# Every second quad takes its head pairs in the other order, and the maximum pass runs eight steps ahead in place of six

### What is the reference?

```python
x = x + _L0_attn_a_ref(_layernorm(x), ...)   # a memory layer
x = x + _L0_ffn_ref(_layernorm(x), ...)      # 16 experts, top 4
x = x + _L0_attn_b_ref(_layernorm(x), ...)   # attention 1, rotary
x = x + _L0_ffn_ref(_layernorm(x), ...)
x = x + _L1_attn_a_ref(_layernorm(x), ...)   # attention 2, four levels
x = x + _L1_ffn_ref(_layernorm(x), ...)      # 8 experts, top 2
x = x + _L1_attn_b_ref(_layernorm(x), ...)   # a recurrent layer
x = x + _L1_ffn_ref(_layernorm(x), ...)

def _mha(x, w_in, b_in, w_out, b_out):       # one level of attention 2
    ...
    scores = jnp.einsum('bhqd,bhkd->bhqk', q, k) / jnp.sqrt(jnp.asarray(hd, x.dtype))
    attn = jax.nn.softmax(scores, axis=-1)
    out = jnp.einsum('bhqk,bhkd->bhqd', attn, v)
```

### What was edited?

The lists of steps are built with the pairs of groups in the order 0, 1, 1, 0, 0, 1, 1, 0 over the quads in place of 0, 1, 0, 1, 0, 1, 0, 1. The maximum products begin at slot -8 in place of -6, and each stands two slots earlier against the contexts (step t + 11 in slot t). Two slots are added at the front, and the last two slots that held a maximum product hold none. The number of products, reductions and exponentials is the same.

```diff
-AHEAD = 6
+AHEAD = 8
...
         for first in range(0, len(blocks), by_quad):
-            for pair in range(2):
+            for pair in (0, 1) if first // by_quad % 2 == 0 else (1, 0):
                 for n in range(first, first + by_quad, per_step):
```

### What does the profiler show before the change?

How to read it: one execution, slowest core, us unless ns; L and a number is a source line. 1 busy time by engine, 2 the same in 40 slices (tenths; PEclk the granted TensorE clock), 3 DMA queues, 4 the chain that set the end, 5 groups by cost and what they waited for, 6 DMA issues and landing times. The chain is left out here.

```text
span 556.1 us, 6487 instructions; the slowest of 8 cores (548.7 to 556.1 us)
## 1 busy us (share of the span) xinstructions
PE 469.2 (84%) x2143; PEld 278.2 (50%) x2143; DVE 331.9 (60%) x622; ACT 290.2 (52%) x478; POOL 174.6 (31%) x153
## 2 busy tenths in 40 slices
PE   4837969887999997999696999999977898867797
PEld 2426537653523323578464754333334666534586
DVE  4581368936657721587254547566116899784576
ACT  3244536552366763555345667567533665533565
POOL 1660248952000000386300000000004889470075
PEclk9869689999579998999997569999997999996999
DMA  4630006210000000160200000000036653100043
GB/s 128 202 122 0 0 24 169 38 39 0 0 1 0 2 0 1 23 196 12 91 1 1 1 1 1 0 1 0 2 87 234 152 106 84 63 1 1 1 115 68
DMA packets 13681, 27.33 MB, mean 49 GB/s; under 512 B 1824, under 2 KB 4520, under 8 KB 13520
## 3 DMA queue, kind: packets, MB, share of 16 engines
q1 hardware_dynamic: 13648, 26.91, 17.9%
HBM read 26.69 MB, written 0.22 MB: 48 GB/s over the span
## 5 line engine op out<-in xcount | busy, mean ns | idle before, releaser
L1318 DVE TENSOR_REDUCE peak<-ps 128x1 f32<-128x512 f32 (+3 forms) x152 | 96.8, 678 | 59.7 <-PE ps L1061 59.6
L528 POOL TENSOR_TENSOR hl<-hw,hh 128x512 fp32r<-128x512 f32 (+1 forms) x76 | 105.3, 1406 | 47.8 <-ACT hh L430 47.8
L1229 ACT ACTIVATE probs<-ps 128x1024 f32<-128x1024 f32 (+1 forms) x76 | 76.5, 1012 | 42.8 <-PE ps L1095 41.9
L1114 PE MATMUL ps<-probs,spread 128*32 128x512 f32 (+3 forms) x384 | 85.0, 549 | 1.4 <-issue 1.3
L264 POOL TENSOR_TENSOR w_lo<-raw_weights,w_hi 128x768 fp32r<-128x768 f32 x13 | 23.8, 1836 | 161.6 <-DVE w_hi L251 160.4
L430 ACT ACTIVATE hh<-hw 128x512 fp32r<-128x512 f32 (+1 forms) x80 | 45.7, 571 | 47.5 <-DVE hw L493 46.3
L493 DVE TENSOR_TENSOR hw<-hw,row_ring 128x512 f32<-128x512 f32 (+1 forms) x60 | 60.1, 1002 | 3.7 <-DMA row_ring<-expert_rows 1.7
L1061 PE MATMUL ps<-keys,queries 32*128 32x512 f32 (+3 forms) x192 | 54.8, 465 | 3.8 <-DVE peak L1318 3.6
L481 DVE TENSOR_TENSOR hw<-sg,u_ps 128x512 f32<-128x512 f32 (+1 forms) x80 | 48.2, 607 | 10.5 <-PE u_ps L364 5.7
L410 ACT ACTIVATE sg<-g_ps 128x512 f32<-128x512 f32 (+1 forms) x80 | 42.2, 530 | 12.4 <-PE g_ps L364 11.5
L1095 PEld LDWEIGHTS ps<-queries,keys 32*128 32x128 f32 (+1 forms) x192 | 19.0, 217 | 57.3 <-issue 37.4
(11 more groups left out here) (280 smaller groups left out, 787.2 us busy)
## 6 DMA issues: line engine op xcount, KB each, us to landing
row_ring<-expert_rows SPq DMA_DIRECT2D x37, 256.0 KB, 4.3
raw_weights<-in_mlp SPq DMA_DIRECT2D x20, 384.0 KB, 8.4
row_ring<-expert_rows SPq DMA_DIRECT2D x17, 128.0 KB, 4.4
mats_levels<-in_mats_levels SPq DMA_DIRECT2D x1, 1216.0 KB, 6.4
mats_mixing<-in_mats_mixing SPq DMA_DIRECT2D x1, 832.0 KB, 4.6
mats_first<-in_mats_first SPq DMA_DIRECT2D x1, 768.0 KB, 5.1
row_ring<-expert_rows SPq DMA_DIRECT2D x3, 192.0 KB, 3.5
picked_bf<-in_picks SPq DMA_DIRECT2D x1, 512.0 KB, 10.8
```

What stands on the lines that cost most here:

```text
L528: pool.tensor_tensor(hl[:, slot, :], hw[:, slot, :], hh[:, slot, :].bitcast(F32), ALU.subtract).then_inc(sig("h_lo").sem, 1)
L1114: last = pe.matmul(ps[group * ROWS:(group + 1) * ROWS, CONTEXT + bank.number % 2, at:at + level.seq], values, probs[0:level.tile, step % R ...
L1229: act.activation(probs[0:tile, step % RINGS, :, 0:used], ps[0:tile, at:at + 2, 0:used], ACT.Exp, scale=SOFTMAX_SCALE).then_inc(sig("probs" ...
L1318: dve.tensor_reduce(to, of, AX.X, ALU.max).then_inc(sig("peak_found").sem, 1)
```

### How long did it take before?

| | |
|---|---|
| time, median of 3 | 559.24 us |
| the profiled execution | 557.86 us, span of its slowest core 556.1 us (548.7 to 556.1 over 8 cores) |
| busy share of the span | TensorE 84%, VectorE 60%, ScalarE 52%, GpSimd 31% |
| granted TensorE clock, attention 1 | 0.75 in 132 to 146 us, 0.52 in 146 to 160, 1.00 in 170 to 210 |
| granted TensorE clock, attention 2 | 0.50 in 300 to 320 us, 0.74 in 320 to 340, 1.00 in 340 to 360 |
| VectorE waits for the maximum products (L1061) | 59.6 us of idle, 61 times |

### What was expected?

The prediction took TensorE's order of issue to set the pace, VectorE's reductions as second limit. Attention 1 at +1.2 us and attention 2 at -4.2 summed to -3.0 us: 556.5 us, range 552.5 to 561.

### What happened to the run time?

Run time went up by 2.1%.

The changed kernel takes 570.41 us (median of 4 runs, 569.16 to 571.73) against 559.02 us before (median of 4). The ratio is 1.0211, with a 95% interval of 1.0178 to 1.0244: 11.8 us slower (559.02 x 0.0211), outside the predicted range.

What follows compares the result with a forecast made beforehand.

Steps and rivals of the forecast that it cites:

- the sum itself: Both attentions: attention 1 +2.8 - 1.6 = +1.2 us, attention 2 -2.4 - 1.8 = -4.2 us, together -3.0 us.
- The way to the slower side: Attention 2's front also bound by VectorE, nothing fits its idle: 5.6 - 3.4 = +2.2, 561.4 us; slower by over 0.2%: 0.23.
- the moved reductions: Front of attention 2: reductions moved into TensorE's 3.12 us idle before the first scores come free, 2.4 us won.
- Two added slots: Front of attention 1: bound by VectorE, 1.29 us for two reductions, so 2.6 to 3.0 us are added.
- 1.6 would come back: Attention 1: about 1.2 us from pairs that differ, 0.4 us from the last two slots losing their maximum products.
- The pairs always differ after the change: Slots of both attentions: 0.20 us gained in every four, about 1.2 us in attention 1 and 1.4 in attention 2.
- If the clock rose at the same moment: First slots of both attentions: fewer contexts at half speed; left out of the sum, leaning to faster.

### Why was the prediction wrong?

In TensorE's program a slot holds the work of one step: its maximum products (L1061), scores (L1095) and context products (L1114) stand in different slots, a fixed distance apart. A turn (L1077) transposes the row maxima of four steps, and ScalarE copies them out; an averaging (L1123) averages a coarse level of attention 2. The main cause of the 11.8 us: the maximum pass, started two slots earlier, moved turns of attention 2 into the very slots (17, 21, 25) in which the coarse levels are averaged. The averaging writes the PSUM bank of the turn and waits until ScalarE has copied the turned rows out, so TensorE idled 1.32, 1.68 and 1.80 us, and its clock fell to half after such waits. With the averagings moved two slots earlier the loss fell from 2.11% to 0.64%, so about 8.2 us lie there (some 5 to 11 by the intervals); with the averagings moved into the turn slots of the old kernel, and nothing else changed, that kernel rose to 1.0121 of its time.

- The step that failed most was the sum itself. It counted slots by their maximum products, reductions and pairs alone, and left out the other work that is pinned to slot numbers. The averagings stay at fixed slots (5, 9 and 13 after the first 512-token step), while the turns move with the distance. Attention 2 was forecast 4.2 us shorter; it came out 4.6 us longer at the median of the cores (113.1 to 117.7) and 11.0 at the longest (114.4 to 125.4). The way to the slower side, +2.2 us from both fronts, left that work out too. The waits could have been foreseen from the code before, which lists what stands in each slot; no row of the old trace could show them.
- In attention 2 the moved reductions would fill 3.12 us of idle and win 2.4 us. This failed. TensorE works in order: the maximum products of four more steps and a second turn now stand ahead of the first scores, which started 14.3 us after the first maximum product in place of 10.6. By the first context 0.3 to 1.3 us were lost, not won.
- Two added slots would cost attention 1 2.6 to 3.0 us, and 1.6 would come back. The front is bound as said, the sizes were off. The first context came 23.0 us after the first maximum product in place of 19.2, so the front cost 3.8 us. At half clock a slot with only maximum products takes 1.57 us (VectorE's reductions start at 145.45 and at 147.02), not the 1.29 of its reductions, which makes 3.1 us for two. The second turn moved too, into the slot of the first scores, and ScalarE copies its rows ahead of the first exponential: it waited 5.89 us for that turn, and TensorE then idled 1.60 us for the exponentials. And only 0.5 us came back afterwards. Together +3.3 us (76.1 to 79.4) where +1.2 was said.
- The pairs always differ after the change, worth 0.20 us in every four slots. Right: the cycle went from 175.58 - 168.16 = 7.42 to 7.24 us, and the slot with a turn won nothing, as said. With the order of pairs alone, attention 2 took 2.1 us less than before.
- If the clock rose at the same moment, fewer contexts would run at half speed. It rose later: in 160 to 170 us the granted clock was 1.00 on every core before, and 0.65 to 0.85 after. The order of pairs alone kept it at 0.53 there on the slowest core, took attention 1 from 76.1 to 79.4 us, and the kernel to 1.0084 of its time. Why it rises later stays open.

How much of the loss is wait and how much is clock can be bounded from the stretch between the first and the last context of attention 2. On cores where the clock rose at a like moment (0.88 and 0.89 in 320 to 330 us) and stayed at 1.00 from 330 us on, it took 88.7 us in the kernel before and 92.2 us with the averagings in its turn slots: 3.5 us for the waits. On cores with 0.63 to 0.70 in that window it took 92.9 to 93.6 us after the change and 86.6 us with the averagings moved away: 6.3 to 7.0 us for waits and clock together, so about 3 us are clock, an estimate across two kernels. The time of the kernel is that of its slowest core, and three cores of the changed kernel, whose clock rose later still (0.58 to 0.65 in 330 to 340 us), took 99.9 to 101.5 us. With the averagings moved away, the five cores at 0.55 to 0.70 in that window took 91.1 to 92.1: there waits and clock cost 7.8 to 10.4 us.

The 0.64% that remain with the averagings moved away (0.24 to 1.04%) are 0.0064 x 559 = 3.6 us, in line with the 3.3 us of attention 1. In the profiles the slowest core of that kernel took 560.7 us against 556.1 before, and 4.2 of these 4.6 us are in attention 1. So without the collision, too, the change cost time.

### What carries over to other kernels?

When one stage of a software pipeline is moved against the others, list everything that is tied to a slot number and shares a buffer with it, and check each for a new coincidence; moving the averagings by the same two slots saved about 8.2 of 11.8 us. Work that is moved to the front of a pipeline runs at the front's price: in order ahead of what everything waits for, and here at half clock. A wait in a dense stretch costs more than itself if the clock falls after it: 4.8 us of TensorE idle ahead of the averagings went with 7.8 us and more on the slowest cores.

### What was not expected of the hardware?

On the slowest core of the changed kernel, the granted clock fell from 1.00 to half after a TensorE wait of 1.32 us at 353 to 354 us, and a context then took 1.92 us in place of 1.05. A wait of this length does not always bring it down: in the old kernel with its averagings moved into its turn slots, the granted clock stayed at 1.00 from 340 to 380 us on six cores of eight, the slowest with its waits of 1.32 to 1.44 us among them. In the Trainium skill, TensorE: Matmul & The Clock Gate, Part 1, the clock is gated by how busy the array has been of late; the fall after the wait of 1.32 us agrees with it.

The clock rose at different moments on different cores of one kernel. After the change, on the slowest core, TensorE was busy for 10.0 of 10 us from 320 to 330 us at a granted clock of 0.50. With only the order of pairs changed, the cores differed among themselves: attention 1 took 74.9 us on one and 80.5 us on two.
